# Probabilities turned in the rounded four byte format, under a second name of that format at the same addresses

## What was changed

`probs` is allocated on a stack of its own that is closed at once, and `prob_words`, of the same shape but of type F32R, is allocated at the same addresses. The turns of L463 read `prob_words` against `ident_r` and write the bank under its F32R view. All that writes the probabilities still goes by `probs`, in F32. The rounded identity is made near the start of the kernel on GpSimd, with a semaphore of its own, and no longer in period 13.

```diff
--- before.py
+++ after.py
@@ -131,8 +131,8 @@
         x_in = [[sem(f"x_in{b}_{half}") for half in range(2)] for b in range(BATCH)]
         wd_in, wp_in = sems("wd_in"), sems("wp_in")
         wlat_in, bias_in, rows_in, w1_in, w2_in = (sem(n) for n in ("wlat_in", "bias_in", "rows_in", "w1_in", "w2_in"))
-        still_filled, filled, ident_done, consts = (
-            sem(n) for n in ("still_filled", "filled", "ident_done", "consts"))
+        still_filled, filled, ident_done, ident_r_done, consts = (
+            sem(n) for n in ("still_filled", "filled", "ident_done", "ident_r_done", "consts"))
         b2_hi_done, b2_split = sem("b2_hi_done"), sem("b2_split")
         bias_turned, bias_done = sem("bias_turned"), sem("bias_done")
         wlat_hi_done, wlat_split = sem("wlat_hi_done"), sem("wlat_split")
@@ -203,7 +203,10 @@
         qT_hi = [sb(f"qT_hi{s}", [P, SEQ], F32R, att) for s in range(2)]
         qT_lo = [sb(f"qT_lo{s}", [P, SEQ], F32R, att) for s in range(2)]
         yT_hi, yT_lo = sb("yT_hi", [P, SEQ], F32R, att), sb("yT_lo", [P, SEQ], F32R, att)
-        probs = [sb(f"probs{s}", [P, P_COLS], F32, att) for s in range(2)]
+        words = ExitStack()
+        probs = [sb(f"probs{s}", [P, P_COLS], F32, words) for s in range(2)]
+        words.close()
+        prob_words = [sb(f"prob_words{s}", [P, P_COLS], F32R, att) for s in range(2)]
         pT_last = sb("pT_last", [P, P], F32, att)
         pT_hi, pT_lo = sb("pT_hi", [P, PT_COLS], F32R, att), sb("pT_lo", [P, PT_COLS], F32R, att)
         att.close()
@@ -268,7 +271,7 @@
                 p = first + 2 * times
 
         WAKING, AWAKE = 6, 3
-        CONSTS = 8
+        CONSTS = 7
 
 
 
@@ -457,10 +460,12 @@
                     pe.wait_ge({AT_TURN: score_row_done, AT_SELECT: rank_row_done, AT_RANK: rank_done}[at.fixed - 1][0], 1)
                 if at.fixed == 1 and n < CH:
                     pe.wait_ge(x_split, CH + n + 1)
+                if at.fixed == 1:
+                    pe.wait_ge(ident_r_done, 1)
                 a = 0
                 for i in tiles:
                     for j in range(i, TILES):
-                        last = pe.transpose(dst[:, a:a + P], p_tile(s, j)[:, i * P:(i + 1) * P], ident[:, :])
+                        last = pe.transpose(dst[:, a:a + P].bitcast(F32R), prob_words[s][:, P_OFF[j] + i * P:P_OFF[j] + (i + 1) * P], ident_r[:, :])
                         a += P
                 last.then_inc(pt_ready, 1)
 
@@ -531,7 +536,6 @@
             def rank_rows(b, dst):
 
                 pe.wait_ge(rank_done[b], 1)
-                pe.wait_ge(consts, CONSTS)
                 for j in range(TILES):
                     last = pe.transpose(dst[:, j * P:(j + 1) * P].bitcast(F32R), rank[:, j:j + 1].to_broadcast([P, P]),
                                         ident_r[:, :])
@@ -1222,6 +1226,8 @@
             pool.affine_select(out=ident[:, :], in_=ident[:, :], compare_op=ALU.not_equal, fill=1.0, base=0,
                                pattern=[[-1, P]], channel_multiplier=1).then_inc(ident_done, 1)
             split_wd(0, 0, 0)
+            pool.wait_ge(ident_done, 1)
+            pool.tensor_tensor(ident_r[:, :], ident[:, :], zero[:, 0:P], ALU.add).then_inc(ident_r_done, 1)
             pool.memset(mask_row[:, :], 0.0).then_inc(filled, 1)
             pool.memset(later[:, :], 1.0).then_inc(filled, 1)
             pool.wait_ge(filled, 4)
@@ -1256,7 +1262,6 @@
                     pool.iota(behind[:, :], pattern=[[-P, TILES]], base=SEQ - 1, channel_multiplier=-1,
                               allow_small_or_imprecise_dtypes=True).then_inc(consts, 1)
                     pool.memset(minus_half[:, :], -0.5).then_inc(consts, 1)
-                    pool.tensor_tensor(ident_r[:, :], ident[:, :], zero[:, 0:P], ALU.add).then_inc(consts, 1)
                     pool.memset(ones_row[:, :].bitcast(F32), 1.0).then_inc(consts, 1)
                     pool.wait_ge(rows_in, 64)
                     split(b2_hi[:, :], b2_lo[:, :], b2_all[0:1, :], b2_hi_done, b2_split, 0)
```

## What the kernel has to compute

```python
def attention(x, W_lat, b_lat, W_d, b_d, W_proj, b_proj):   # B, T, C = 2, 512, 256; NH, L = 16, 128
    k = x @ W_lat + b_lat
    q = (x @ W_d + b_d).reshape(Bx, Tx, NH, L)
    q = jnp.transpose(q, (0, 2, 1, 3))
    att = jnp.einsum('bhtl,bsl->bhts', q, k) * scale
    att = jnp.where(causal[None, None], att, -jnp.inf)
    att = jax.nn.softmax(att, axis=-1)
    y = jnp.einsum('bhts,bsl->bhtl', att, k)
    return y.transpose(0, 2, 1, 3).reshape(Bx, Tx, NH * L) @ W_proj + b_proj

x = layernorm(x + attention(x, ...))
scores = x @ router_weight + router_bias[0]
top_scores, indices = jax.lax.top_k(scores, K)              # K = 256 of 512
selected = jnp.take_along_axis(x, indices[:, :, None], axis=1)
processed = gelu(selected @ w1 + b1) @ w2 + b2              # 1024 wide inside
x = layernorm(x with processed * sigmoid(top_scores) added at indices)
```

## Baseline

| | |
|---|---|
| time, median of three runs | 297.59 us (297.49 to 297.62) |
| the profiled execution's own time | 297.53 us |
| its span | 295.8 us |
| granted TensorE clock over the span | 0.995 of full speed |
| PE busy | 287.0 us, 97% |
| DVE busy | 223.5 us, 76% |
| ACT busy | 211.7 us, 72% |
| POOL busy | 144.5 us, 49% |
| L463, turns of the probabilities | 320, 45.3 us, mean 272 ns |
| L536, turns of the ranks | 8, 1.0 us, mean 241 ns |

### Profiler output for the unedited kernel

The page is one execution under the profiler, slowest core; times in us unless marked ns, Lnnn a source line. Parts: engine busy times, 40 slices in busy tenths (PEclk is TensorE's granted clock), DMA queues, the critical chain, the costliest instruction groups (busy, mean ns, idle before and its releaser), DMA issues.

```text
span 295.8 us, 6304 instructions
## 1 busy us (share of the span) xinstructions
PE 287.0 (97%) x1942; PEld 261.3 (88%) x1942; DVE 223.5 (76%) x699; ACT 211.7 (72%) x582; POOL 144.5 (49%) x204
## 2 busy tenths in 40 slices
PE   8999999999999999999999999999999999999991
PEld 4887999999999999999999999999999999999991
DVE  3688777777777777777888788988778877498585
ACT  3688777777777777777777777777788777763532
POOL 3557533333333348655555756556547512185012
PEclk9999999999999999999999999999999999999998
DMA  6682111111111111111101111111110000000004
GB/s 192 111 289 87 50 36 30 33 35 32 35 35 35 35 37 34 39 35 37 34 26 36 34 38 35 39 35 35 39 37 20 19 21 0 2 1 0 2 2 140
DMA packets 17738, 13.42 MB, mean 45 GB/s; under 512 B 1433, under 2 KB 17458, under 8 KB 17714
## 3 DMA queue, kind: packets, MB, share of 16 engines
q1 hardware_dynamic: 17714, 13.13, 15.5%
HBM read 12.07 MB, written 1.05 MB: 44 GB/s over the span
## 4 chain that ended last, share of the span: by engine, by line
PE 88%; DVE 6%; ACT 1%; issue 1%; SPq 1%; DMA 1%; POOL 1%; POOLq 0%; DVEq 0%; ACTq 0%
PE bank L364 17%; PE bank L366 17%; PE bank L365 17%; PE bank L463 11%; PE ps_out L364 6%; PE ps_out L366 6%; PE ps_out L365 6%; PE bank L513 2%; PE bank L443 2%; DVE x L1048 1%; DMA bias_rows<-in_L_ffn_b 1%; PE bank L552 1%; DVE sel L1056 1%; PE bank L554 1%; DVE beats L1083 1%
## 5 line engine op out<-in xcount | busy, mean ns | idle before, releaser
L721 ACT ACTIVATE probs<-probs,negmax 128x512 f32<-128x512 f32 (+3 forms) x128 | 72.6, 575 | 7.0 <-DVE negmax L887 5.6
L1209 POOL TENSOR_TENSOR wd_hi<-wd_raw,zero 128x256 fp32r<-128x256 f32 x32 | 24.6, 770 | 93.9 <-DVE probs L944 87.7
L728 ACT CAST pT_hi<-bank 128x512 fp32r<-128x512 f32 (+2 forms) x96 | 43.5, 488 | 33.0 <-PE bank L463 33.0
L894 DVE TENSOR_TENSOR pT_lo<-bank,pT_hi 128x512 fp32r<-128x512 f32 (+2 forms) x96 | 53.0, 553 | 10.7 <-ACT pT_hi L728 10.7
L887 DVE CUSTOM_DVE_ANT_0 probs<-bank,mask_row 128x512 f32<-128x512 f32 (+3 forms) x128 | 59.2, 482 | 0.6 <-PE bank L366 0.6
L463 PE MATMUL bank<-ident,probs 128*128 128x128 f32 x320 | 45.3, 272 | 0.0
L463 PEld LDWEIGHTS bank<-ident,probs 128*128 128x128 f32 x320 | 38.5, 140 | 5.3 <-issue 0.2
L364 PE MATMUL ps_out<-wp_hi,yT_hi 128*128 128x256 f32 x128 | 38.5, 301 | 0.1
L364 PE MATMUL bank<-kT_hi,qT_hi 128*128 128x512 f32 (+2 forms) x96 | 37.7, 393 | 0.2 <-DVE qT_lo L841 0.2
L904 DVE TENSOR_TENSOR yT_lo<-bank,yT_hi 128x512 fp32r<-128x512 f32 x32 | 22.1, 691 | 19.0 <-PE bank L366 12.9
L366 PE MATMUL ps_out<-wp_hi,yT_lo 128*128 128x256 f32 x128 | 36.2, 283 | 0.0
(11 more groups left out here) (150 smaller groups left out, 743.7 us busy)
## 6 DMA issues: line engine op xcount, KB each, us to landing
wd_raw<-in_L_attn_W_d SPq DMA_DIRECT2D x32, 128.0 KB, 2.2
wp_raw<-in_L_attn_W_proj SPq DMA_DIRECT2D x32, 128.0 KB, 2.1
wf_raw<-in_L_ffn_w SPq DMA_DIRECT2D x2, 1024.0 KB, 6.8
x_nat<-in_L_attn_x SPq DMA_DIRECT2D x4, 256.0 KB, 3.0
out<-x SPq DMA_DIRECT2D x3, 256.0 KB, 2.2
out<-x SPq DMA_DIRECT2D x2, 128.0 KB, 2.0
wlat_raw<-in_L_attn_W_lat SPq DMA_DIRECT2D x1, 128.0 KB, 3.4
bproj_all<-in_L_attn_b_proj SPq DMA_DIRECT2D x1, 128.0 KB, 3.3
```

Source lines behind the costliest of these rows:

```text
L721: act.activation(p_tile(s, j), p_tile(s, j), ACT.Exp, bias=negmax[:, s, j:j + 1], scale=-1.0, accum_out=sums[:, s, j:j + 1]).then_inc(exp_ ...
L728: act.copy(pT_hi[:, turns[n][3]], turns[n][2]).then_inc(pt_hi_done, 1)
L894: dve.tensor_tensor(pT_lo[:, dst], src, pT_hi[:, dst].bitcast(F32), ALU.subtract).then_inc(pt_lo_done, 1)
L1209: pool.tensor_tensor(hi, src, nothing, ALU.add).then_inc(hi_done, 1)
```

## Timing with the edit

The kernel now needs 1.8% less time.

| | before | after |
|---|---|---|
| time, median | 297.61 us (297.49 to 297.72) | 292.45 us (292.16 to 292.50) |
| ratio, 95% interval | | 0.9819 (0.9801 to 0.9837) |
| span of the profiled execution | 295.8 us | 290.4 us |
| PE busy | 287.0 us | 280.5 us |
| DVE busy | 223.5 us | 224.0 us |

A forecast was written before the change was run, and what follows sets the result against it. The prediction took TensorE to bound the kernel; cheaper turns save 0.31 us a period, 9.9 us over 32 periods, less about 1 us of losses: 297.59 - 9.9 + 1.0 = 288.7 us, between 286.3 and 291.8.

The forecast's parts named there:

- What sets the time: TensorE bounds the kernel: 88% of the chain of waits, filling one head's period of 7.53 us from end to end.
- the price of a turn: Blocks of seven and three: a rounded turn takes 0.07 us on the chain, read from the ranks; a plain one 0.109.
- the toll: Product behind a rounded block takes 0.30 us against 0.23, about 0.07 once a block; 0.25 us a period with it, 0.39 without.
- Losses: About 1 us taken off for PE waits behind VectorE and for first periods that are not PE's alone.
- Whether VectorE gave back the gain: Queries product waits for VectorE's bank reading, 0.30 us apart; some tenths of a microsecond return in periods with layernorm or selection pieces.
- The way to the other side: Rounded stationary tiles of real data load more slowly, 0.12 us a turn, ending near 301 us; slower given chance 0.04.
- The identity's copy: Rounded identity made at GpSimd's start, delaying only masks that nobody waits for yet; worth nothing.

## Review

### Why the forecast gain of 8.9 us came out as 5.2 us

**What sets the time.** The forecast said that TensorE fills the period and that the turns lie on its path. Right: in the middle stretch PE was busy throughout in both kernels, and the period fell by what TensorE's pieces became cheaper. The main cause of the outcome is the price of the ten turns of a period: they saved 0.19 us and not the 0.31 of the forecast. With the product behind each block counted in, seven plain turns took 0.76 us and seven rounded ones 0.56 + 0.07 = 0.63; three plain ones 0.33 and three rounded ones 0.21 + 0.06. That is 0.19 us a period, and the period went from 7.52 to 7.34 us.

**The step that failed first: the price of a turn.** It was taken from a single block of four turns (the ranks, 0.28 us), divided to 0.07 each and carried over to a block of seven as 0.49 us. Seven took 0.56. The 0.07 was a mean of unlike turns: in that block of four the first two took 0.06 us each and the other two 0.08. In the changed kernel the first two of a block also took 0.06 each and every further one about 0.09, so that a longer block costs more a turn: 0.21, 0.38 and 0.56 us for three, five and seven. With two turns left out of every block of seven, the block became 0.18 us shorter, 0.09 each. Of the time per period, this mis-sized term is 0.25 - 0.19 = 0.06 us, about 1.9 us in all.

**The step that failed second: leaving the toll half out.** The forecast read that the product behind a rounded block takes 0.07 us more, reckoned 0.25 us a period with this toll and 0.39 without, and then took 0.31, a value between. The toll was there behind both blocks in the kernel after (0.19 and 0.18 us for products of 0.12). That is 0.31 - 0.25 = 0.06 us a period, another 1.9 us. Together with the first step it explains 3.8 us; the forecast missed by 3.75 us, so the rest was nearly right.

**Losses.** The forecast took off 1 us. At 0.19 us a period, 32 periods would have given 6.1 us and the kernel gained 5.2, so the losses came to 0.9 us. The first 25.6 us gave nothing, though a block of seven and one of three lie in them. The middle periods gave 4.94 us in 29, where 0.19 each would have been 5.5: some 0.6 us was lost, most of it in a few periods.

**Whether VectorE gave back the gain.** The forecast named the right wait, the queries product behind VectorE's reading of its bank, but as the reason of some tenths of loss. In the changed kernel it costs almost nothing: with VectorE's maxima put ahead of the low part of y the kernel took 292.11 us against 292.45. But it stands right below: with 64 of the 320 turns left out as well, the changed kernel took 291.05 us, 1.4 us less where 5.8 us of TensorE work was gone by the block's price, and with the new order on VectorE 287.17 us. So the forecast of 8.9 us could hardly have come true even with cheaper turns: the floor of about 7.3 us a period, 0.2 us below the old period, caps any saving in TensorE's block of seven near 0.2 us a period in this order of work. The trace of before had shown 0.30 us between the end of VectorE's reading and the start of the queries, which was read as room for 0.30. Only half of it was room. Reading and queries of one period before, and of the same period after:

```profile
79.13 0.08 DVE L887 DVE_READ_ACCUMULATOR2_ANT negmax<- 128x1 f32 x1
79.43 0.48 PE L364 MATMUL bank<-xT_hi,wd_hi 128*128 128x512 f32 x1
...
77.96 0.08 DVE L891 DVE_READ_ACCUMULATOR2_ANT negmax<- 128x1 f32 x1
78.11 0.48 PE L367 MATMUL bank<-xT_hi,wd_hi 128*128 128x512 f32 x1
```

The gap went from 0.22 to 0.07 us, and with fewer turns, where the queries do wait, it was 0.06. In periods with 0.30 us before (154.33 to 154.63) it was 0.15 after (151.42 to 151.57), and 0.15 too in such a period with fewer turns (143.35 to 143.50), where the first pass of the queries took 0.40 us for its 0.23. In either kind about 0.15 us could be used, and the changed kernel used nearly all of it.

**The way to the other side.** The fear was that stationary tiles of real data load more slowly than a broadcast column, 0.12 us a turn. They cost 0.09 us against 0.109 for the plain ones, so the sign held. Four turns of real data inside a block of seven took 0.30 us, the four of the broadcast column 0.28. The identity's copy moved to the start: the second block of seven began at 25.59 us against 25.58, worth nothing, as forecast. It was not run alone.

**Why 0.09 and not less.** This stays in part open. An extra rounded product ahead of each turn of the blocks of seven cost 0.12 us, whether it had 128 moving columns (319.92 us) or 64 (318.45 us), so the moving side is not what is paid for there. The 0.06 us of the first two turns of a block shows that a rounded turn can follow at that distance; the record of a turn's weight load is as long in both kernels, 140 ns before and 141 after. Whether the load or the issue makes the 0.09 was not parted: no run changed the number of stationary columns. The Trainium skill, "TensorE: Matmul & The Clock Gate", section "Back-to-back issue gap", says that in a row of loads and matmuls both set the spacing, and gives about 81 ns for 128 moving columns; the chain here gives 0.56 / 7 = 0.080 us as the mean inside the block, which agrees, and 0.09 with the product behind it. The same page of the Trainium skill, section "LDWEIGHTS (loading the stationary operand)", has the load go by the number of stationary columns; by its formula an estimate for 128 of them is 107 ns. The pair of extra product and turn took 0.21 us, 0.106 for each of its two loads, which is near it, while turns among themselves took 0.09 and the first two 0.06, and there the measurement decides.

### What to carry to other kernels

Price a short instruction from blocks of at least two lengths, or cut the chain inside one block, and count the instruction behind the block with it: a block of four gave a mean of 0.07 us where every turn behind the second costs 0.08 to 0.09. A toll that has been read belongs wholly in the sum. Before forecasting what a shorter stretch on the busiest engine brings, follow the loop through the other engines that returns once a period: here its length, 7.3 us, lay only 0.2 us under the period, and leaving out turns worth 5.8 us brought 1.4 until VectorE's order was changed. The time between the end of a reading and the start of the product that waits for it is not all room: here 0.06 to 0.15 us of it remained where the product did wait.

### What the runs showed of the hardware

- A plain four byte turn of 128 x 128 costs 0.109 to 0.11 us in a row, the first as much as the last. A rounded one costs 0.06 for the first two of a block and about 0.09 for each further one, 0.56 for seven, and the product behind the block takes 0.06 to 0.07 us more on the chain. By recorded starts the product behind a plain block stands out too (0.21 us to the next start, 0.18 behind a rounded block, 0.11 to 0.12 among their neighbours); block and product together took 0.89 us plain and 0.74 rounded.
- A rounded product with 128 stationary and 128 moving columns took 0.13 us on the chain behind a rounded turn and 0.06 behind another product. Half the moving columns brought next to nothing: a pair of such a product and a turn took 0.21 us with 64 and with 128, and the kernels' times lay 1.5 us apart over 224 products.
- The granted clock stayed at 1.00 of full speed, the upper level of 2.4 GHz, through the stretches of turns in both formats.
